# Causal attention of a decoder layer: scores also formed transposed, row maxima from a product of their own, row sums by a matmul, head groups pipelined two ahead

## What was changed

Per group of four heads, TensorE now makes the scores twice. One product, in float32r, has queries on the partitions and serves the row maxima alone; the negated maxima are transposed, copied, and put by four transfers as a 97th row under the queries, against a row of ones under the keys. The other product, in float32, has keys on the partitions and gives the transposed scores less the maxima, so that the exponential's result goes to the values product with no transpose. A bank holds 512 columns of one or several heads, eleven fills a group for each of the two. Row sums come from a product with a matrix of ones, for 32 rows a head, so that they stand beside the outputs; VectorE inverts all 128 x 512 of them and GpSimd multiplies. The maxima of group n + 1 are made in between the scores of group n, and the projections of group n + 2 as well. The parts without rotation now also go through a tile of their own (nst, kst) and eight transfers, so that a group's operands take 16 transfers on the SyncE queue, issued after the last scores of group n. The product with Wo is added group by group into x1. Loops over the batch are unrolled.

```diff
+FILLS_S = ([(0, (h,)) for h in range(GROUP)] + [(1, (h,)) for h in range(GROUP)] + [(2, (0, 1)), (2, (2, 3)), (3, (0, 1, 2, 3))])
+FILLS_M = [(0, (0, 1, 2, 3)), (1, (0, 1)), (1, (2, 3))] + [(2, (h,)) for h in range(GROUP)] + [(3, (h,)) for h in range(GROUP)]
...
-        bank = [ctx.enter_context(nc.psum_tensor(f"bank{k}", [P, 512], F32)) for k in range(8)]
+        ST, MX, PJ = banks("scoresT", 2), banks("maxima", 2), banks("project", 2)
+        OUT, SUM = banks("values", 1)[0], banks("sums", 1)[0]
...
         def _(sp):
-            def group(b, g):
-                n = b * NG + g
-                sp.wait_ge(s_rope, n * 2 + 2 + 2)
-                for j in range(GROUP):
-                    slot = (g % 2) * GROUP + j
-                    rows = slice(j * 32, j * 32 + 32)
-                    sp.dma_start(QT[0:32, slot, :], rEO[rows, 0, :]).then_inc(s_qk, 16)
-                    sp.dma_start(QT[32:64, slot, :], rEO[rows, 1, :]).then_inc(s_qk, 16)
+            def operands(k):
+                sp.wait_ge(s_rope, 2 * k + 2)
+                for h in range(GROUP):
+                    slot, rows = (k % 2) * GROUP + h, slice(h * NOPE, (h + 1) * NOPE)
+                    sp.dma_start(QT[0:32, slot, :], rEO[rows, 0, :]).then_inc(s_qk[k % 2], 16)
+                    sp.dma_start(QT[32:64, slot, :], rEO[rows, 1, :]).then_inc(s_qk[k % 2], 16)
+                sp.wait_ge(s_ts, pj.count["K", k])
+                for h in range(GROUP):
+                    slot, rows = (k % 2) * GROUP + h, slice(h * NOPE, (h + 1) * NOPE)
+                    sp.dma_start(QT[ROPE:QK, slot, :], nst[rows, :]).then_inc(s_qk[k % 2], 16)
+                    sp.dma_start(KT[ROPE:QK, slot, :], kst[rows, :]).then_inc(s_qk[k % 2], 16)
+                if k % NG < 2:
+                    sp.wait_ge(s_kpe, k // NG + 1)
+                    first = (k % 2) * GROUP
+                    sp.dma_start(KT[0:ROPE, first:first + GROUP, :],
+                                 kps[:, :].unsqueeze(1).to_broadcast([ROPE, GROUP, SEQ])).then_inc(s_kp[k % 2], 16)
+            def maxima(m):
+                sp.wait_ge(s_ts, pj.count["NEG", m])
+                for h in range(GROUP):
+                    sp.dma_start(QT[QROW:QROW + 1, (m % 2) * GROUP + h, :], negs[h:h + 1, :]).then_inc(s_nr, 16)
+            operands(0)
+            operands(1)
+            maxima(0)
+            for n in range(GROUPS):
+                if n + 1 < GROUPS:
+                    maxima(n + 1)
+                if n + 2 < GROUPS:
+                    sp.wait_ge(s_st, NF * (n + 1))
+                    operands(n + 2)
...
         def _(pool):
-            def repeat(b, gi):
-                n = b * NG + gi
-                pool.wait_ge(s_rs, n + 3)
-                pool.wait_ge(s_on, n + 1)
-                pool.sem_inc(s_aux, 1)
-                g.tensor_copy(rsum[:, :, :], rinv[:, :].unsqueeze(2).to_broadcast([P, TB * GROUP, VD])).then_inc(s_rb, 1)
+            def divide(n):
+                pool.wait_ge(s_ri, n + 1)
+                pool.wait_ge(s_oc, 2 * n + 2)
+                g.tensor_tensor(out=osb[:, :], in0=osb[:, :], in1=rinv[:, :], op=ALU.mult).then_inc(s_og, 1)
...
         def _(dve):
-            def neg_max(b, u):
-                _, i, _ = unit(u)
-                ps, _ = tile("units", ("S", u), b)
-                if u >= 2 * LEAD:
-                    dve.wait_ge(s_exp, b * UNITS + u - 2 * LEAD + 1)
-                v.tensor_reduce(out=negmax[:, u % (2 * LEAD):u % (2 * LEAD) + 1], in_=ps[:, 0:(i + 1) * P], axis=AX.X, op=ALU.max,
-                                negate=True).then_inc(s_nm, 1)
-            def evac_pt(b, u):
-                _, i, j = unit(u)
-                ps, done = tile("units", ("PT", u), b)
-                v.tensor_copy(PTs[:, (u // GROUP) % 2, j, 0:(i + 1) * P], ps[:, 0:(i + 1) * P]).then_inc(done, 1)
+            def neg_max(m, f):
+                i = m * NF + f
+                block_, heads = FILLS_M[f]
+                n, w = len(heads), (block_ + 1) * P
+                dve.wait_ge(s_mx, i + 1)
+                if f == 0 and m > 0:
+                    dve.wait_ge(s_pj, pj.index["NEG", m - 1] + 1)
+                v.tensor_reduce(out=negmax[:, block_, heads[0]:heads[0] + n],
+                                in_=MX[i % 2][:, 0:n * w].rearrange("p (h k) -> p h k", h=n), axis=AX.X, op=ALU.max,
+                                negate=True).then_inc(s_nm, 1)
...
+            def invert(n):
+                dve.wait_ge(s_oc, 2 * n + 2)
+                v.reciprocal(rinv[:, :], rinv[:, :]).then_inc(s_ri, 1)
+            def add(w, t):
+                ps = tile("Wo", w, t)
+                if w % NG:
+                    dve.wait_ge(s_tv, pj.count["Wo", w - 1, t])
+                v.tensor_tensor(out=rows(w // NG, t), in0=ps[:, :], in1=rows(w // NG, t), op=ALU.add).then_inc(s_tv, 1)
...
         def _(act):
-            def evac_nk(section, kind, b, g, heads=range(GROUP)):
-                n = b * NG + g
-                ps, done = tile(section, (kind, g), b)
-                for j in heads:
-                    rows = slice(j * NOPE, (j + 1) * NOPE)
-                    dst = (QT if kind == "N" else KT)[ROPE:QK, (g % 2) * GROUP + j, :]
-                    a.activation(dst, ps[rows, :], ACT.Copy, scale=QK ** -0.5 if kind == "N" else 1.0).then_inc(s_nk, 1)
-                if GROUP - 1 not in heads:
-                    return
-                act.wait_ge(s_nk, n * (2 * GROUP) + (GROUP if kind == "N" else 2 * GROUP))
-                act.sem_inc(done, 1)
-            def exps(b, u):
-                g, i, j = unit(u)
-                if u % 16 == 0:
-                    act.wait_ge(s_rs, b * NG + g + 1)
-                act.wait_ge(s_nm, b * UNITS + u + 1)
-                ps, done = tile("units", ("S", u), b)
-                if u >= LEAD:
-                    k, n = plan.place("units", ("PT", u - LEAD), b)
-                    act.wait_ge(filled[k], n + 1)
-                a.activation(probs[:, u % LEAD, 0:(i + 1) * P], ps[:, 0:(i + 1) * P], ACT.Exp,
-                             bias=negmax[:, u % (2 * LEAD):u % (2 * LEAD) + 1], accum_out=sums[:, g % 2, i, j:j + 1]).then_inc(s_exp, 1)
-                act.wait_ge(s_exp, b * UNITS + u + 1)
-                act.sem_inc(done, 1)
+            def queries(k):
+                ps = tile("N", k)
+                if k > 0:
+                    act.wait_ge(s_qk[(k - 1) % 2], QK_DONE * ((k + 1) // 2))
+                a.activation(nst[:, :], ps[:, :], ACT.Copy, scale=QK ** -0.5).then_inc(s_ts, 1)
+            def exps(n, f):
+                i = n * NF + f
+                j, heads = FILLS_S[f]
+                act.wait_ge(s_st, i + 1)
+                if n > 0:
+                    act.wait_ge(s_pv, TB * (n - 1) + j + 1)
+                w = SEQ - j * P
+                a.activation(PT[j][:, heads[0]:heads[-1] + 1, :],
+                             ST[i % 2][:, 0:len(heads) * w].rearrange("p (h q) -> p h q", q=w), ACT.Exp).then_inc(s_ex, 1)
...
         def _(pe):
-            def transposes(b, u):
-                _, i, _ = unit(u)
-                pe.wait_ge(s_exp, b * UNITS + u + 1)
-                ps, done = tile("units", ("PT", u), b)
-                for j in range(i + 1):
-                    last = te.transpose(ps[:, j * P:(j + 1) * P], probs[:, u % LEAD, j * P:(j + 1) * P], ident[:, :])
-                last.then_inc(done, 1)
-            def spread(section, b, g):
-                pe.wait_ge(s_rb, b * NG + g + 2)
-                ps, done = tile(section, ("R", g), b)
-                for i in range(TB):
-                    last = te.transpose(ps[:, i * P:(i + 1) * P],
-                                        rsum[:, i * GROUP:(i + 1) * GROUP, :].rearrange("p j d -> p (j d)"), ident[:, :])
-                last.then_inc(done, 1)
+            def maxima(m, f):
+                i = m * NF + f
+                block_, heads = FILLS_M[f]
+                n, w = len(heads), (block_ + 1) * P
+                if f == 0:
+                    pe.wait_ge(s_qk[m % 2], QK_DONE * (m // 2 + 1))
+                    pe.wait_ge(s_kp[m % 2], 16 * (m // NG + 1))
+                if i >= 2:
+                    pe.wait_ge(s_nm, i - 1)
+                ps = MX[i % 2]
+                for x, h in enumerate(heads):
+                    slot = (m % 2) * GROUP + h
+                    te.matmul(ps[:, x * w:(x + 1) * w], QT[0:QK, slot, block_ * P:w].bitcast(F32R),
+                              KT[0:QK, slot, 0:w].bitcast(F32R), start=(x == 0), stop=False)
+                te.matmul(ps[:, 0:n * w].rearrange("p (h k) -> p h k", h=n)[:, :, block_ * P:w], identb[:, :],
+                          maskb[:, :].unsqueeze(1).to_broadcast([P, n, P]), start=False, stop=True).then_inc(s_mx, 1)
+            def shifts(m):
+                ps = tile("NEG", m)
+                pe.wait_ge(s_nm, NF * (m + 1))
+                for i in range(TB):
```

(249 more changed lines are left out.)

736 lines of the change are left out of this document (327 added, 409 removed).

## What the kernel has to compute

```
n, d, h = 512, 512, 16            # sequence, width, heads; batch 4; float32
q = (x @ Wqa @ Wqb).reshape(b, n, h, 96)             # x after layernorm
q_nope, q_pe = q[..., :32], q[..., 32:]
ckv = x @ Wkva
compressed_kv, k_pe = ckv[..., :128], ckv[..., 128:] # k_pe shared by the heads
kv = (compressed_kv @ Wkvb).reshape(b, n, h, 64)
k_nope, v = kv[..., :32], kv[..., 32:]
qf = concatenate([q_nope, rope(q_pe)]); kf = concatenate([k_nope, rope(k_pe)])
scores = einsum('bnhd,bmhd->bhnm', qf, kf) / sqrt(96)
probs = softmax(where(tril, scores, min))
x = x + einsum('bhnm,bmhd->bnhd', probs, v).reshape(b, n, 512) @ Wo
x = x + xattn(layernorm(x), itok, ctx)               # not touched
x = x + ffn(layernorm(x), ...)                       # not touched
```

## Where the time went without the edit

| what | value |
|---|---|
| time, median of 3 runs | 1125.7 us (1123.07 to 1128.84) |
| span of the profiled execution | 1126.7 us |
| TensorE, VectorE, ScalarE, GpSimd busy | 86%, 42%, 39%, 22% |
| first and last start of an exponential | 52.0 and 537.1 us |
| last start of the second layernorm's output (xn, L571) | 558.9 us |
| TensorE busy from 80 to 520 us, in stretches of 40 us | 34.9 to 38.0 us each |

### Profiler output for the unedited kernel

One profiled execution on the slowest core, in us unless ns is written; L12 is line 12 of the kernel. 1 busy time (PEld: TensorE's weight loads), 2 busy tenths in 40 slices (PEclk: granted clock), 3 DMA queues, 4 the chain that ended last, 5 costly groups with the idle time before them and its releaser, 6 DMA issues. The chain is left out here.

```text
span 1126.7 us, 18585 instructions
## 1 busy us (share of the span) xinstructions
PE 967.6 (86%) x4914; PEld 562.6 (50%) x4915; DVE 471.1 (42%) x1105; ACT 438.9 (39%) x1057; POOL 253.1 (22%) x297
## 2 busy tenths in 40 slices
PE   4599999988888889999659999389878999999993
PEld 2255555546455555555448887243333444444441
DVE  2467636666276654766442332463652000000000
ACT  1267633665246642667223333123211232322321
POOL 1232123121221212221210000340352223232231
PEclk9799999999999999999969999699988999999997
DMA  4432213320232202351023343234475454545542
GB/s 177 112 113 81 71 23 89 119 62 23 45 106 80 73 12 52 136 181 54 10 92 117 118 136 116 84 121 140 161 264 184 101 89 89 98 83 96 89 79 37
DMA packets 47322, 110.25 MB, mean 98 GB/s; under 512 B 7056, under 2 KB 7056, under 8 KB 45456
## 3 DMA queue, kind: packets, MB, share of 16 engines
q1 hardware_dynamic: 24944, 55.06, 17.0%
q0 software_dynamic: 11216, 29.76, 12.1%
q10 hardware_dynamic: 11088, 24.52, 5.9%
HBM read 47.18 MB, written 50.07 MB: 86 GB/s over the span
## 5 line engine op out<-in xcount | busy, mean ns | idle before, releaser
L752 PE MATMUL bank<-KT,QT 96*128 96x512 f32 (+3 forms) x512 | 188.9, 453 | 13.9 <-DMA KT<-KT 10.0
L639 ACT ACTIVATE probs<-bank,negmax 128x128 f32<-128x128 f32 (+3 forms) x256 | 135.4, 529 | 166.2 <-DVE negmax L488 127.5
L488 DVE TENSOR_REDUCE negmax<-bank 128x1 f32<-128x128 f32 (+3 forms) x256 | 124.6, 488 | 71.0 <-PE bank L754 63.4
L1115 PE MATMUL c_H<-w,c_xT 128*128 x312 | 143.4, 602 | 2.0 <-issue 1.3
L761 PE MATMUL bank<-ident,probs 128*128 128x128 f32 x640 | 114.5, 278 | 17.3 <-ACT PTs L678 15.3
L1170 DVE TENSOR_TENSOR c_a<-c_H,c_sil 128x256 f32<-128x256 f32 x51 | 21.6, 424 | 227.4 <-ACT c_sil L1151 227.3
L761 PEld LDWEIGHTS bank<-ident,probs 128*128 128x128 f32 x640 | 70.9, 142 | 79.4 <-issue 42.2
L494 DVE COPY PTs<-bank 128x128 f32<-128x128 f32 (+2 forms) x192 | 92.5, 484 | 39.1 <-PE bank L761 35.9
L1115 PE MATMUL c_Y<-w,c_aT 128*128 (+1 forms) x204 | 96.2, 594 | 1.7 <-ACT c_aT L1157 0.9
L752 PEld LDWEIGHTS bank<-KT,QT 96*128 96x128 f32 x512 | 78.6, 194 | 33.7 <-issue 30.4
L1115 PEld LDWEIGHTS c_H<-w,c_xT 128*128 128x128 f32 x312 | 56.1, 189 | 64.6 <-issue 64.5
(11 more groups left out here) (214 smaller groups left out, 1460.4 us busy)
## 6 DMA issues: line engine op xcount, KB each, us to landing
xn<-xs_c SPq DMA_DIRECT2D x39, 288.0 KB, 3.5
xs_c<-pad ACTq DMA_DIRECT2D x36, 288.0 KB, 2.1
QT<-rEO SPq DMA_DIRECT2D x128, 64.0 KB
w<-in_w SPq DMA_DIRECT2D x8, 1024.0 KB, 5.0
xn<-xs_b SPq DMA_DIRECT2D x19, 256.0 KB, 2.6
ys_b<-xn ACTq DMA_DIRECT2D x19, 256.0 KB, 2.1
xs_b<-pad ACTq DMA_DIRECT2D x18, 256.0 KB, 2.1
w<-in_w SPq DMA_DIRECT2D x9, 512.0 KB, 3.6
```

The source lines that it names most:

```text
L488: v.tensor_reduce(out=negmax[:, u % (2 * LEAD):u % (2 * LEAD) + 1], in_=ps[:, 0:(i + 1) * P], axis=AX.X, op=ALU.max, negate=True).then_inc ...
L639: a.activation(probs[:, u % LEAD, 0:(i + 1) * P], ps[:, 0:(i + 1) * P], ACT.Exp, bias=negmax[:, u % (2 * LEAD):u % (2 * LEAD) + 1], accum_ ...
L752: te.matmul(ps[:, 0:(i + 1) * P], QT[:, slot, i * P:(i + 1) * P], KT[:, slot, 0:(i + 1) * P], start=True, stop=False)
L1115: last = self.nc.tensor.matmul(out, l, r, start=(c == 0 and n == 0), stop=(c == chunks - 1 and n == len(terms) - 1))
```

## Expected

The prediction took TensorE's stream and its waits to bound the attention stage: +66 us for groups, about 30 back at the end, 12 for a later start, an unknown few for the clock; sum +48, giving 1172 us, range 1115 to 1220.

## Timing with the edit

Change in run time: +11.1%.

The changed kernel takes 1248.9 us (median of 4 runs, 1246.5 to 1260.9) against 1127.2 us; the ratio is 1.111 (95% interval 1.107 to 1.115).

A forecast was written before the change was run, and what follows sets the result against it.

The forecast's parts named there:

- The mechanism named: Attention stage: 16 transfers issued in a row by SyncE after a group's last scores leave TensorE still for 7 to 9 us.
- TensorE's own need: TensorE's work per group of heads in the attention stage hardly changes: 26 us before and 26.6 us after.
- let the stream close up: Attention stage: lighter ScalarE and VectorE work would close the waits in TensorE's stream; no separate size given.
- 35 us a group with the standstill: Attention stage: a group takes about 35 us including the standstill, 14 times 4.7 or +66 us.
- The maxima fills with their masks: TensorE, per group: added float32r score product for maxima, 2.1 to 2.8 us, plus a second mask, 0.9 us.
- The sums: TensorE, per group: the added products for the row sums cost 2.1 us.
- the transposes of the probabilities that went: TensorE, per group: 40 transposes are taken out, saving 4.3 us.
- The way to the other side: Transfers issue faster or their wait is covered; TensorE runs near 28.5 us a group, about 1075 us; chance of faster 0.19.
- unknown few: A clock that falls in TensorE's standstills adds a few microseconds, left without a figure.
- The later first exponential: Start of the attention stage: a later first score costs 12 us.
- the last two groups and a shorter end give back 30 us: End of the attention stage: the last two groups, without the transfer wait, and the shorter end return about 30 us.

## Looking back

### Why the prediction was right in direction and wrong in size

The forecast was slower, by 48 us, with 1115 to 1220 as range; the kernel became 122 us slower and lies outside.

**The mechanism named was the main cause.** The prediction said that 16 transfers in a row, issued at 0.62 us each after a group's last scores, would leave TensorE standing for 7 to 9 us a group. The changed kernel stands still 98 us in 12 standstills, 7.0 us a group over the 14 groups that can have one. With a third set of slots, so that the transfers no longer wait for those scores, the changed kernel fell from 1248.9 to 1147.5 us; with the four transfers of the maxima issued by ScalarE as well, to 1127.2 us, 1.003 of the kernel before in the same job. So the waits for SyncE's queue, with the low clock behind them, account for all but about 3 us of the 122. Both kernels also load one table less and compute other numbers, because tiles are shared to make room. What follows the stage took as long as before (564.5 us behind the second layernorm, against 567.8), so that the difference is the stage's. Halving the issue alone, half of the transfers on ScalarE's queue, gave 49 us in a single execution with every byte still moved.

**The step that failed is the size of the part that the standstill is added to.** The prediction set TensorE's own need at "26 us before and 26.6 us after" a group, hoped that lighter ScalarE and VectorE work "would let the stream close up", and came to 35 us a group with the standstill. From group 2 to 15 the changed kernel took 39.6 us a group: 7.3 us still and 32.3 at work. With the queue's waits taken away (three sets, the maxima's transfers issued by ScalarE) TensorE was busy 354 of 360 us at full clock and a group still took 30.5 us. That is the need, 3.9 us over the estimate. The 4.6 us by which a group is over the 35 of the prediction are 64 us in 14 groups, and this is most of the miss of 74.

Most of the 3.9 us was missing from the figure for the kernel before already. The prediction took 30.3 us a group, the average from first to last exponential, and 26 us of work in it, where its trace has TensorE busy 27.6 us a group over that whole stretch (442 of 485 us). And a group of the two middle batches takes more than this average, since in the last batch no projections of a next one are made. Eight such groups of the kernel before, then eight of the kernel without the queue's waits (us, then busy us and count of PE, PEld, DVE, ACT, POOL, then clock, DMA share, GB/s):

```profile
145.69:414.66 268.97, 240.71 (x1636) 144.81 (x1632) 159.75 (x340) 139.85 (x372) 56.09 (x60) 0.99 0.23 66
```

```profile
129.79:379.51 249.72, 246.25 (x1362) 129.84 (x1361) 147.87 (x208) 77.91 (x140) 56.19 (x53) 1.00 0.30 81
```

That is 30.1 us of work in 33.6, and 30.8 in 31.2. So the forecast that the need hardly changes, by +0.6 us, came out (+0.7); its level was some 4 us too low.

That the change of the need came out was partly luck, since single prices were off on both sides. Timelines show them from start to start, which a mean duration doesn't. The maxima fills with their masks take 0.30 to 0.71 us each, 4.6 us a group where 3.0 to 3.7 was set. The sums take 2.6 (0.99, 0.76, 0.54 and 0.33 us) where 2.1 was set. The product with Wo, taken apart by group, comes to 3.4, where 12 times the 0.23 us of two in a row would be 2.8: in three of its four parts the first product starts 0.33 to 0.42 us before the next. Together this is 2 us or a little more. On the other side the transposes of the probabilities that went had taken 5.1 us a group and not 4.3, and the mask products of the scores fell from 1.6 to 0.6 us and the values products from 2.9 to 2.4, where nothing was set.

**The way to the other side was priced by the same estimate.** "TensorE runs near its need, 28.5 us a group, for about 1075 us" (the prediction's own terms give about 1083) was tested outright: without the queue's waits the rewrite takes 1127 us. It trades transposes and copies for products, and TensorE has no less to do. From the start to the end of the attention stage, the kernel before and then this one:

```profile
0.00:558.90 558.90, 482.52 (x3266) 291.81 (x3267) 324.94 (x707) 281.26 (x745) 122.11 (x151) 0.98 0.27 81
```

```profile
0.00:558.10 558.10, 507.12 (x2722) 266.12 (x2723) 311.56 (x471) 157.73 (x284) 132.90 (x157) 0.97 0.35 100
```

TensorE is busy 507 us in place of 483, ScalarE 158 in place of 281, and the stage ends at the same time. Without the row sums' products the same kernel takes 1102 us.

**The clock.** The "unknown few" microseconds for a fallen clock are real in the trace (granted 0.50, 1.2 GHz, for 5.6 us behind an 11.0 us standstill), but filling eight standstills with products changed the median by 1.5 us and the profiled stage by 15 us, so its share of the time is not settled.

**Start and end.** The later first exponential, 12 us forecast, was 14.9. That the last two groups and a shorter end give back 30 us was not worked out in the prediction. From first to last exponential 26 us of it are there (14 times 9.3 us more a group would be 130, and it is 104). The end was to be shorter and is 5.3 us longer: the kernel after has VectorE invert 128 x 512 sums in place of 128 x 16, in four parts of 3.4 us together. The sums are added up at 659.2, but VectorE first norms the batch before the last, and GpSimd scatters it before it multiplies. Timeline of the kernel after:

```profile
664.89 1.90 DVE L474 TENSOR_SCALAR xn<-x,mv,rstd 128x512 f32<-128x512 f32 x4
...
666.71 3.38 DVE L546 RECIPROCAL rinv<-sums 128x128 f32<-128x128 f32 x4
...
670.16 0.96 POOL L316 DMA_INDIRECT xs_b<-xn,pos_cur  x1 [0.30 <-issue]
671.15 0.87 POOL L352 TENSOR_TENSOR osb<-osb,rinv 128x128 f32<-128x128 f32 x2
...
672.62 0.77 PE L803 MATMUL project<-wo_high,OT_high 128*128 128x512 f32 x1 [8.38 <-POOL OT_low L357]
```

TensorE waits 8.4 us for the last group's product with Wo, in every kernel with the rewrite. Without the queue's waits the time from first to last exponential is 466 us, 19 less than the 485 of before. A first exponential 12.7 us later (64.7 against 52.0) and an end 5.3 us longer take that back.

### What to carry to other kernels

Here a transfer cost its issuing queue 0.6 us whether it moved 2 KB or 64 KB: count the transfers of a stage on each queue, and look at what event frees their destination, before counting engine work. Read the need of the engine that bounds a stage from a stretch in its steady state, and not from an average that takes in a lighter last part: here it was 33.6 us a group against 30.3. When work is taken from one engine by giving it to the fullest one, price the new products start to start in a timeline, with masks and weight loads. A run that leaves work out tells what bounds a stage only if no queue stands between: here it was 11 us slower at first, and 25 us faster once the queue was out of the way.

### What the runs showed of the hardware

- A transfer of one row of 2 KB took SyncE's queue as long as one of 64 KB: the tile view of the kernel after has a median of 589 ns for them and 592 ns for those of 64 KB.

```profile
L236 SPq DMA_DIRECT2D QT<-negs x64: 497/589/2370, 59.1 to 637.2; - x64
```

```profile
L220 SPq DMA_DIRECT2D QT<-rEO x64: 530/592/1686, 29.3 to 608.3; - x64
```

- The issue can be much slower. In the kernel with a third set of slots and without the sums' products, with the shared key part (512 KB) right ahead of them and ScalarE's own transfers beside them, the four of 2 KB took 5.54 us to issue; at the turn from group 2 to 3 of the kernel after they had taken 2.42. Which of the two neighbours did it was not separated.
- The Trainium skill, "DMA: Bandwidth & Descriptors", section "Issuing engines are not separate DMA queues", says that starting transfers on several engines at once only saves the sequencer's time to start them, "which is usually small relative to the DMA itself". The trace agrees with the first half, and with the second for one transfer at most: here the issue was 0.63 us, against 2.0 to 2.6 us from issue to landing, but sixteen in a row were 10 us of issue a group, and splitting it was worth 49 us.
- VectorE's reciprocal took five times as long as a maximum over as many elements. Page of the kernel after:

```profile
L454 DVE RECIPROCAL rinv<-rinv 128x512 f32<-128x512 f32 x15 | 50.1, 3341 | 0.0
```

A maximum over the same 128 x 512 took 0.69 us, and the inversion of 128 x 16 in the kernel before 0.24 us.
